# Three-pass split operands for the second stage's input, gate and up projections, softplus per channel block, rings of three

## The chip, the cores and the metric

The kernel runs on one core of a Trainium2 chip. The metric is device time in microseconds (us), the median over several executions. Engines are named as in the profile: PE (matrix multiplies; PEld its weight loads), DVE (vector), ACT (scalar, activation functions), POOL (GpSimd), SP (here only a queue of transfers).

## The reference

Sixteen sequences of 512 positions and 256 features go through four residual blocks. The change concerns the third and fourth.

```python
x = x + hyena(layernorm(x), ...)          # first stage: projection, two long convolutions by DFT
x = x + ffn(layernorm(x), w_gate, w_up, w_down)
x = x + mamba(layernorm(x), W_in, ...)    # second stage begins here
x = x + ffn(layernorm(x), w_gate, w_up, w_down)

def mamba(x):
    xh, z = split(x @ W_in + b_in)                 # 2 x 512 channels
    xh = silu(conv4(xh) + conv_b)
    Bmat = (xh @ W_x + b_x)[..., 16:]              # 16 states
    delta = softplus(xh @ W_dt + b_dt)             # 512 channels
    h[t] = exp(delta[t] * A) * h[t-1] + delta[t] * Bmat[t] * xh[t]
    y[t] = sum over states of h[t] + xh[t] * D
    return (y * silu(z)) @ W_out + b_out
def ffn(x):
    return (silu(x @ wg) * (x @ wu)) @ wd          # 256 -> 768 -> 256
```

## The kernel before

The program has a setup, a first stage (two sequences at a time) that leaves its result in device memory, and a second stage, which takes most of the time. In the setup and in the first stage the projections already multiply split operands: a number is held as a leading part (`hi`) and a remainder (`lo`), both of type F32R, and a product is the sum of three passes, `PASSES = ((0, 0), (0, 1), (1, 0))`. In the second stage all products take plain F32 operands.

Layout in the second stage: channels on the 128 partitions, the 512 positions along a row. The 512 inner channels are four blocks (`KI = 4`), the 768 of the ffn six (`KH = 6`), the 256 features two (`KD = 2`). For each sequence the recurrence runs in 32 units: a unit `u` is one channel block and two of the sixteen states (`GN = 2`). Per unit:

- ACT makes the decay, two `Exp` over 511 positions (`decays`), into one of two buffers in the accumulator memory;
- POOL makes the drive, `b_all * du` (`make_drive`), into a ring of `DRIVES = 4` buffers;
- DVE runs `tensor_tensor_scan` over 1024 elements (`scan_unit`), into a ring of `STATES = 4` buffers;
- PE adds the states up by eight transposes (`sum_states`).

All else is hung into this series of units. `pipeline` walks 32 units per sequence, a sweep; after each unit every engine does the parts whose slot, a number in the tables `PE_AT`, `ACT_AT`, `POOL_AT`, `DVE_AT`, is due. Slots of a sequence run from about -32 (its layer norm, while the sequence before it is scanned) through 0 to 31 (its own scan) to 69 (its ffn, while the next one or two are scanned). So in a sweep in the middle PE does the input projection, convolution and step projection of sequence b+1, the sums of b, and the output projection and ffn of b-1. Each engine works strictly in this written order; semaphores hold it where an operand is late. PE's results go to three work banks (`WORK = 3`), handed out by tables such as `in_bank` and `step_bank`; a tile waits until the last reader of its bank is done.

Names that are used below: `input_proj` (8 tiles of 128 channels, each two multiplies), `gate` and `up` (6 tiles each), `steps` (4 tiles of four multiplies), `b_rows` (the 16 states' input), `output_proj` (4 tiles; its last multiply adds `b_out` with a row of ones), `down`, `turn` (transposes of the normalised input), `turn_y`, `short_conv`.

The step width before: `put_pre` copies the four tiles of `steps` into `delta[p]`; `softplus_exp` then takes `Abs` and `Exp(-x)` of all 2048 columns at once; DVE's `softplus_onep` adds one and keeps what was lost in rounding; ACT's `softplus_log` takes the logarithm; POOL's `softplus_fix` and DVE's `step_size` finish block by block. The compiler places ACT's table loads (Silu, Exp and Ln come from different tables).

The first sequence has nothing ahead of it, so its whole chain, from layer norm to the first scan, stands alone at the head of the second stage.

Of the kernel before, what the change touches and what calls it, by code (L numbers as in the profile page):

```python
# [17 lines left out]
F32 = mybir.dt.float32  # L18
F32R = mybir.dt.float32r
# [23 lines left out]
DRIVES = 4  # L43
STATES = 4
# [35 lines left out]
def build(nc, a, out):  # L80

    ctx = ExitStack()
    with ctx:
# [44 lines left out]
        wg = sb("wg", [P, KD, HID])  # L128
        wu = sb("wu", [P, KD, HID])
# [11 lines left out]
        b_out = sb("b_out", [1, D])  # L141
        ones = sb("ones", [1, P])
# [13 lines left out]
        wg_parts = [sb(f"wg_{part}", [P, KD, HID], F32R, phase1) for part in ("hi", "lo")]  # L156
        wu_parts = [sb(f"wu_{part}", [P, KD, HID], F32R, phase1) for part in ("hi", "lo")]
# [8 lines left out]
        with setup:  # L166
# [9 lines left out]
            wp = sb("wp", [P, KD, E], F32, setup)  # L176
            a_exp = sb("a_exp", [P, KI, NS], F32, setup)
# [25 lines left out]
            def _(sp):  # L203
# [8 lines left out]
                sp.dma_start(bp[:], a["L0_attn_a_proj_b"].partition_broadcast(P)).then_inc(s_load[2], 16)  # L212
                sp.dma_start(w_dt[:], a["L0_attn_b_W_dt"].rearrange("(k p) n -> p k n", p=P)).then_inc(s_load[2], 16)
# [6 lines left out]
            def _(act):  # L220
# [7 lines left out]
                act.dma_start(b_out[:], a["L0_attn_b_b_out"].rearrange("(o n) -> o n", o=1)).then_inc(s_load[4], 16)  # L228
                act.wait_ge(s_aclip, 1)
# [14 lines left out]
                for parts, w in ((wp_parts, wp), (wg_parts, wg), (wu_parts, wu)):  # L244
                    nc.scalar.copy(parts[0][:], w[:]).then_inc(s_high, 1)
# [13 lines left out]
            def _(pool):  # L259
# [4 lines left out]
                nc.gpsimd.memset(ones[:], 1.0).then_inc(s_const, 1)  # L264
# [4 lines left out]
            def _(dve):  # L269
# [14 lines left out]
                for n, (parts, w) in enumerate(((wp_parts, wp), (wg_parts, wg), (wu_parts, wu))):  # L284
# [38 lines left out]
        with work:  # L323
# [185 lines left out]
            def _(act):  # L509
# [35 lines left out]

                stagger(act, front, step, ffn)
# [170 lines left out]
        with work:  # L717
            w_in = sb("w_in", [P, KD, 2 * DI], F32, work)
# [3 lines left out]
            x_t = sb("m_xt", [P, KD, L], F32, work)  # L722
# [24 lines left out]
            w_loaded, xf_loaded = sem("w_in_loaded"), sem("x_front_loaded")  # L747
# [693 lines left out]
```

## Time and profile before

| | |
|---|---|
| median of 3 runs | 3274.25 us (3273.5 to 3274.58) |
| the profiled execution | 3274.1 us, its span 3272.3 us |
| busy in the span | PE 88%, DVE 74%, POOL 56%, ACT 45% |
| second stage | from about 1123 us to the end |
| mean granted clock of PE | 0.949 of full speed |

An engine's busy share is a mean over stages with different limits. The second stage, with its filling at the head, its even middle and its emptying at the tail, is read stretch by stretch; a line such as L1027 is a line of the kernel, and the operand names of a row (`pm` a work bank, `py` the bank of the sums, `pd` the decays, `m_xt` the turned input) are the program's.

### The profile page before, as it was taken

To read this page: it belongs to the slowest core of one execution; us is meant where nothing else is said; L and a number is where in the kernel's file an instruction comes from. 1 tells how busy PE (TensorE), PEld (TensorE's weight loads), DVE (VectorE), ACT (ScalarE), POOL (GpSimd) and SP (SyncE) were. 2 spreads that over 40 slices of the span, in tenths; PEclk is the share of its full clock that TensorE was granted. 3 is DMA by queue.
4 is the path that set the end of the run, shared out by engine and by line. 5 is a ranking of instruction groups with operands and counts; after the bars stand their busy time and mean duration, and the time that the engine had idled before them with its cause. 6 is when DMAs were issued, how large, how long until landed. Compare 5 with 4: busy or idle time off the path is not lost. (4 is left out here: it accounts for less than half of the span.)

```text
span 3272.3 us, 36468 instructions
## 1 busy us (share of the span) xinstructions
PE 2883.2 (88%) x12484; PEld 1970.9 (60%) x12484; DVE 2412.1 (74%) x2776; ACT 1478.6 (45%) x2125; POOL 1838.4 (56%) x968
## 2 busy tenths in 40 slices
PE   3788888888888658799999999999999999999988
PEld 3577677777767425555556656656556556565565
DVE  4787878888887337786876876877867868768782
ACT  2111111111111146476566675675675765665751
POOL 0333323333332136876876776867857758767780
PEclk7899999999999879899999999999999999999989
DMA  3000000000000110110110210210201102101100
GB/s 102 7 20 19 13 13 19 19 13 18 20 13 7 52 52 13 53 53 20 71 53 20 72 53 20 72 46 27 72 18 55 62 11 73 52 20 65 52 14 13
DMA packets 58213, 120.00 MB, mean 37 GB/s; under 512 B 8001, under 2 KB 35650, under 8 KB 58050
## 3 DMA queue, kind: packets, MB, share of 16 engines
q1 hardware_dynamic: 54336, 117.88, 10.3%
q8 instruction: 89, 1.46, 0.2%
q10 hardware_dynamic: 3714, 0.05, 0.1%
q14 instruction: 74, 0.61, 0.1%
HBM read 100.62 MB, written 17.30 MB: 36 GB/s over the span
## 5 line engine op out<-in xcount | busy, mean ns | idle before, releaser
L1336 DVE TENSOR_TENSOR_SCAN state<-pd,drive 128x1024 f32<-128x1024 f32 x512 | 1155.9, 2279 | 343.0 <-ACT pd L1174 265.6
L1290 POOL TENSOR_TENSOR drive<-b_all,du 128x1024 f32<-128x1024 f32 x512 | 1209.1, 2384 | 352.5 <-DVE state L1336 352.5
L1174 ACT ACTIVATE pd<-delta,a_neg 128x511 f32<-128x511 f32 x1024 | 661.2, 682 | 278.4 <-DVE state L1336 276.3
L877 PEld LDWEIGHTS py<-ident,state 128*128 128x128 f32 x4096 | 479.2, 145 | 254.5 <-issue 129.0
L877 PE MATMUL py<-ident,state 128*128 128x128 f32 x4096 | 530.3, 280 | 93.5 <-DVE state L1336 79.4
L561 POOL TENSOR_TENSOR prod<-prod 128x512 f32<-128x512 f32 x128 | 256.1, 2029 | 442.5 <-DVE prod L634 442.5
L1027 PE MATMUL pm<-xh,w_dt 128*128 128x512 f32 x512 | 229.3, 602 | 12.3 <-ACT xh L1206 12.3
L982 PE MATMUL pm<-m_xt,w_in 128*128 128x512 f32 x512 | 237.3, 602 | 2.8 <-ACT m_hidden L1198 2.0
L1002 PE MATMUL pm<-m_hidden,tap_diag 128*128 128x512 f32 x512 | 227.8, 593 | 0.8 <-ACT xh L1202 0.8
L1126 PE MATMUL pm<-wd,m_hidden 128*128 128x256 f32 x768 | 189.9, 405 | 34.5 <-DVE m_hidden L1377 34.5
L520 ACT ACTIVATE gated<-ps 128x512 f32<-128x512 f32 x96 | 57.5, 599 | 310.0 <-PE ps L464 263.5
L526 ACT COPY quarters<-ps 128x512 f32<-128x512 f32 x64 | 37.5, 586 | 341.3 <-PE ps L440 341.3
L1299 POOL TENSOR_TENSOR expo<-onep,expo 128x512 f32<-128x512 f32 x64 | 87.7, 1391 | 183.4 <-ACT onep L1226 183.4
L1126 PEld LDWEIGHTS pm<-wd,m_hidden 128*128 128x128 f32 x768 | 154.0, 206 | 60.3 <-DVE m_hidden L1377 38.2
L1111 PE MATMUL pm<-m_xt,wu 128*128 128x512 f32 x384 | 176.7, 597 | 10.5 <-DVE m_hidden L1377 10.5
L634 DVE TENSOR_TENSOR prod<-quarters,spec 128x1024 f32<-128x1024 f32 x128 | 184.3, 1500 | 0.0
L1086 PE MATMUL pm<-m_xt,wg 128*128 128x512 f32 x384 | 181.4, 604 | 1.4 <-ACT m_xt L1193 0.8
L1027 PEld LDWEIGHTS pm<-xh,w_dt 128*128 128x128 f32 x512 | 96.1, 193 | 134.1 <-issue 134.1
L473 PE MATMUL ps<-wd,hidden 128*128 128x256 f32 x768 | 168.5, 379 | 0.8 <-DVE hidden L661 0.8
L448 PE MATMUL ps<-quarters,dft_inv 128*128 128x256 f32 x512 | 122.2, 393 | 46.7 <-DVE quarters L121 46.7
L473 PEld LDWEIGHTS ps<-wd,hidden 128*128 128x128 f32 x768 | 145.9, 190 | 20.9 <-DVE hidden L661 1.2
L1002 PEld LDWEIGHTS pm<-m_hidden,tap_diag 128*128 128x128 f32 x512 | 93.4, 190 | 102.6 <-issue 100.8
(150 smaller groups left out, 4367.6 us busy)
## 6 DMA issues: line engine op xcount, KB each, us to landing
b_all<-b_mid SPq DMA_DIRECT2D x128, 512.0 KB, 5.7
x_in<-in_L_attn_a_x SPq DMA_DIRECT2D x16, 512.0 KB, 3.2
x_mid<-x_res SPq DMA_DIRECT2D x16, 512.0 KB, 2.6
x_front<-x_mid SPq DMA_DIRECT2D x16, 512.0 KB, 4.4
x_back<-x_mid SPq DMA_DIRECT2D x16, 512.0 KB, 3.9
out_x<-x_back SPq DMA_DIRECT2D x16, 512.0 KB, 3.2
filt<-in_L_attn_a_filter_time SPq DMA_DIRECT2D x1, 1024.0 KB, 12.7
w_dt<-in_L_attn_b_W_dt SPq DMA_DIRECT2D x1, 1024.0 KB, 14.7
```

The source lines that it names most:

```text
L473: mm = nc.tensor.matmul(ps[p][t][:, :D], hidden[:, m, t * P:(t + 1) * P], wd[:, m, :], start=(m == 0), stop=(m == KH - 1))
L561: nc.gpsimd.tensor_tensor(at[:, :, 0:D], at[:, :, 0:D], at[:, :, D:], op).then_inc(spec_summed[p], 1)
L634: nc.vector.tensor_tensor(prod[:, r, 2 * h:2 * h + 2], quarters[:, 2 * h:2 * h + 2], spec[:, s, 2 * h:2 * h + 2, r * D:r * D + 2 * D], ALU ...
L877: mm = nc.tensor.matmul(ps_y[:, t * P:(t + 1) * P], state[u % STATES][:, j, t * P:(t + 1) * P], ident[:], start=(g == 0 and j == 0 and t = ...
L982: mm = nc.tensor.matmul(ps[in_bank[m]][:], w_in[:, k, m * P:(m + 1) * P], x_t[:, k, :], start=(k == 0), stop=(k == KD - 1))
L1002: mm = nc.tensor.matmul(ps[conv_bank[k]][:], tap_diag[:, k, j, :], xh_pad[:, k, j:j + L], start=(j == 0), stop=(j == TAPS - 1))
L1027: mm = nc.tensor.matmul(ps[step_bank[m]][:], w_dt[:, k, m * P:(m + 1) * P], xh[p][:, k, :], start=(k == 0), stop=(k == KI - 1))
L1086: mm = nc.tensor.matmul(ps[gate_bank[m]][:], wg[:, k, m * P:(m + 1) * P], x_t[:, k, :], start=(k == 0), stop=(k == KD - 1))
L1126: mm = nc.tensor.matmul(ps[down_bank[t]][:, :D], hidden[:, m, t * P:(t + 1) * P], wd[:, m, :], start=(m == 0), stop=(m == KH - 1))
L1174: e = nc.scalar.activation(decay[u % 2][:, j, 1:], delta[p][:, k, 1:], ACT.Exp, scale=a_neg[:, k, n:n + 1])
L1290: nc.gpsimd.tensor_tensor(drive[u % DRIVES][:], b_all[:, g * GN:(g + 1) * GN, :], du[:, k, :].unsqueeze(1).to_broadcast([P, GN, L]), ALU.m ...
L1336: nc.vector.tensor_tensor_scan(state[u % STATES][:].rearrange("p g n -> p (g n)"), decay[u % 2][:].rearrange("p g n -> p (g n)"), drive[u ...
```

## The change

- W_in is loaded in the setup, and W_in and b_out are split there into `hi` and `lo` as the other weights already were; the split gate and up weights are kept for the second stage. The plain copies of gate, up and input weights are gone after the setup.
- The turned input is held in two parts: ACT's `put_turned` writes `hi`, a new DVE part `split` writes `lo`. `input_proj`, `gate` and `up` run three passes of two F32R multiplies instead of two F32 multiplies. `b_out` is added by two F32R multiplies.
- Softplus goes per channel block. ACT takes `Abs` straight from the accumulator bank, `Exp`, one-plus (before on DVE) and `Ln` over 512 columns, four times each; `expo` and `onep` become rings of two such blocks, `delta` a single buffer instead of two.
- The rings of drives and of states have three buffers. 32 is no multiple of three, so at a sequence's first two units a buffer comes back after two units (`reuse`).
- ACT's table loads are written by hand: Silu's table before `silu_in` and `silu_gate`, after each the one table that holds Exp and Ln.
- All slots and bank tables are laid out anew, and with them which semaphore a tile waits on.

```diff
-DRIVES = 4
-STATES = 4
+DRIVES = 3
+STATES = 3
-PE_AT = dict(turn0=-29, in_=(-26, -25, -24, -24, -23, -23, -23, -22), conv=(-21, -21, -18, -17), step=(-14, -13, -13, -13), b=-8,
+PE_AT = dict(turn0=-27, in_=(-26, -25, -25, -24, -23, -23, -23, -22), conv=(-21, -21, -18, -17), step=(-14, -11, -7, -2), b=-9,
...
+                sp.dma_start(w_in[:], a["L0_attn_b_W_in"].rearrange("(k p) n -> p k n", p=P)).then_inc(s_load[6], 16)
...
+                act.wait_ge(s_load[6], 16)
+                act.wait_ge(s_load[4], 112)
+                for parts, w in ((wp_parts, wp), (wg_parts, wg), (wu_parts, wu), (w_in_parts, w_in), (b_out_parts, b_out)):
                     nc.scalar.copy(parts[0][:], w[:]).then_inc(s_high, 1)
...
+            def reuse(u, ring):
+
+                return next(d for d in range(1, UNITS) if (u - d) % UNITS % ring == u % ring)
...
-                    for k in range(KD):
-                        mm = nc.tensor.matmul(ps[in_bank[m]][:], w_in[:, k, m * P:(m + 1) * P], x_t[:, k, :],
-                                              start=(k == 0), stop=(k == KD - 1))
+                    for x_part, w_part in PASSES:
+                        if x_part == 1 and m == 0:
+                            pe.wait_ge(xt_low[0], b * KD + KD)
+                        for k in range(KD):
+                            mm = nc.tensor.matmul(ps[in_bank[m]][:], w_in_parts[w_part][:, k, m * P:(m + 1) * P], xt_parts[x_part][:, k, :],
+                                                  start=((x_part, w_part) == PASSES[0] and k == 0),
+                                                  stop=((x_part, w_part) == PASSES[-1] and k == KD - 1))
...
-                    nc.tensor.matmul(ps[out_bank[t]][:, :D], ones[:], b_out[:], start=False, stop=True).then_inc(out_done, 1)
+                    nc.tensor.matmul(ps[out_bank[t]][:, :D], ones[:], b_out_parts[0][:], start=False, stop=False)
+                    nc.tensor.matmul(ps[out_bank[t]][:, :D], ones[:], b_out_parts[1][:], start=False, stop=True).then_inc(out_done, 1)
...
                 def silu_in(b, p):
+                    nc.scalar.preload_act_table_set("silu_and_others")
                     act.wait_ge(conv_put, b * KI + KI)
...
+                    nc.scalar.preload_act_table_set("natural_log_exp_and_others")
...
+                def softplus_exp(b, m):
+                    act.wait_ge(abs_put, b * KI + m + 1)
+                    nc.scalar.activation(expo[m % 2][:], expo[m % 2][:], ACT.Exp, scale=-1.0).then_inc(exp_done, 1)
+
+                def softplus_onep(b, m):
+                    act.wait_ge(exp_done, b * KI + m + 1)
+                    nc.scalar.activation(onep[m % 2][:], expo[m % 2][:], ACT.Identity, bias=1.0).then_inc(onep_done, 1)
...
+                    back = reuse(u, STATES)
+                    if u >= back or not at(b, 0):
+                        dve.wait_ge(y_summed, b * UNITS + u - back + 1)
...
+                def split(b, w):
+                    for k in range(KD):
+                        dve.wait_ge(xt_high[w], b * KD + k + 1)
+                        nc.vector.tensor_tensor(xt_parts[1][:, k, :], ps[turn_bank[w][k]][:], xt_parts[0][:, k, :], ALU.subtract).then_inc(xt_low[w], 1)
+
+                def softplus_lost(b, k):
+                    dve.wait_ge(onep_done, b * KI + k + 1)
+                    nc.vector.scalar_tensor_tensor(onep[k % 2][:], onep[k % 2][:], 1.0, expo[k % 2][:], ALU.subtract, ALU.subtract).then_inc(lost_done, 1)
```

Where instructions moved, place one: PE in a sweep in the middle, around the step projection (`pm<-xh,w_dt`, four multiplies a tile). Before:

```order
L1027 MATMUL pm<-xh,w_dt 128x512 x4
L872 REGISTER_ALU
L877 MATMUL py<-ident,state 128x128 x8
L1014 ISA
L1027 MATMUL pm<-xh,w_dt 128x512 x4
L1021 REGISTER_ALU
L1027 MATMUL pm<-xh,w_dt 128x512 x8
L872 REGISTER_ALU
L877 MATMUL py<-ident,state 128x128 x8
```

The same place in the change:

```order
L1049 MATMUL pm<-xh,w_dt 128x512 x4
L882 REGISTER_ALU
L887 MATMUL py<-ident,state 128x128 x8
L882 REGISTER_ALU
L887 MATMUL py<-ident,state 128x128 x8
L902 ISA
L915 MATMUL pm<-ident,y_t 128x128 x4
L882 REGISTER_ALU
L887 MATMUL py<-ident,state 128x128 x8
L1031 REGISTER_ALU
L1049 MATMUL pm<-xh,w_dt 128x512 x4
```

Three tiles that stood together now stand apart by sums of states; the third and the fourth have moved to units 25 and 30 of the sweep, among the gate and up tiles.

Place two: ACT at the head of the second stage, the first sequence's softplus (`delta<-pm` the step tile's copy, `b_x` the state input). Before:

```order
L1212 ACTIVATE delta<-pm,b_dt 128x512 x4
L1220 ACTIVATE expo<-delta 128x2048
L1222 ACT_TABLE_LOAD
L1222 ACTIVATE expo<-expo 128x2048
L1226 ACT_TABLE_LOAD
L1226 ACTIVATE onep<-onep 128x2048
L1216 ACTIVATE m_norm<-pm,b_x 16x512
L1174 ACT_TABLE_LOAD
L1174 ACTIVATE pd<-delta,a_neg 128x511 x12
```

In the change, up to the state input:

```order
L1252 ACTIVATE delta<-pm,b_dt 128x512
L1255 ACTIVATE expo<-pm,b_dt 128x512
L1259 ACTIVATE expo<-expo 128x512
L1263 ACTIVATE onep<-expo 128x512
L1267 ACTIVATE expo<-expo 128x512
L1252 ACTIVATE delta<-pm,b_dt 128x512
L1255 ACTIVATE expo<-pm,b_dt 128x512
L1259 ACTIVATE expo<-expo 128x512
L1263 ACTIVATE onep<-expo 128x512
L1271 ACTIVATE m_norm<-pm,b_x 16x512
L1267 ACTIVATE expo<-expo 128x512
```

The state input comes after two blocks instead of after all four, and no table load stands inside the chain.

Place three: PE in a sweep in the middle, where the output projection (`z_silu`, `b_out`) meets the first input tiles. Before:

```order
L1058 MATMUL pm<-b_out,ones 128x256
L952 REGISTER_ALU
L982 MATMUL pm<-m_xt,w_in 128x512 x2
L872 REGISTER_ALU
L877 MATMUL py<-ident,state 128x128 x8
```

In the change:

```order
L1082 MATMUL pm<-b_out_hi,ones 128x256
L1083 MATMUL pm<-b_out_lo,ones 128x256
L962 REGISTER_ALU
L998 MATMUL pm<-m_xt_hi,w_in_hi 128x512 x2
L998 MATMUL pm<-m_xt_hi,w_in_lo 128x512 x2
L998 MATMUL pm<-m_xt_lo,w_in_hi 128x512 x2
L882 REGISTER_ALU
L887 MATMUL py<-ident,state 128x128 x8
```

Two F32 multiplies have become six F32R ones, and PE goes from F32 to F32R and back around them.

## Rows read from the trace of the kernel before

**Rows 1.** The page, part 1: busy us (share of the span) and instructions.

```profile
PE 2883.2 (88%) x12484; PEld 1970.9 (60%) x12484; DVE 2412.1 (74%) x2776; ACT 1478.6 (45%) x2125; POOL 1838.4 (56%) x968
```

**Rows 2.** Windows: PE, PEld, DVE, ACT, POOL busy; clock; first, last of six.

```profile
1500.00:1750.00 250.00, 236.88 (x1047) 148.66 (x1046) 189.58 (x154) 161.27 (x227) 183.14 (x91) 0.99 0.14 47
...
2750.00:3000.00 250.00, 236.72 (x1045) 147.21 (x1043) 192.29 (x157) 163.02 (x229) 182.53 (x92) 0.99 0.12 43
```

**Rows 3.** Tile m_hidden, 1990 to 2240 us: ffn SiLU of two sequences.

```profile
L1240 ACT ACTIVATE m_hidden<-m_hidden x2: 2763/2764/2766, 2071.9 to 2198.8; 128x3072 f32<-128x3072 f32 x2
```

**Rows 4.** PE in order of time: start, us, line, operation, count.

```profile
2112.46 2.00 PE L1057 MATMUL pm<-w_out,z_silu 128*128 128x256 f32 x8
2114.39 0.69 PE L1058 MATMUL pm<-b_out,ones 1*128 1x256 f32 x2
2115.01 1.98 PE L982 MATMUL pm<-m_xt,w_in 128*128 128x512 f32 x4
...
2125.39 3.60 PE L982 MATMUL pm<-m_xt,w_in 128*128 128x512 f32 x8
2128.83 1.04 PE L877 MATMUL py<-ident,state 128*128 128x128 f32 x8
```

**Rows 5.** PE in order of time, first stage, split operands after F32 ones.

```profile
728.76 3.72 PE L448 MATMUL ps<-quarters,dft_inv 128*128 128x256 f32 x16 [1.42 <-DVE quarters L121]
732.13 0.81 PE L464 MATMUL ps<-x_t_hi,wg_hi 128*128 128x512 f32 x2
732.78 0.62 PE L464 MATMUL ps<-x_t_hi,wg_lo 128*128 128x512 f32 x2
733.24 0.62 PE L464 MATMUL ps<-x_t_lo,wg_hi 128*128 128x512 f32 x2
```

**Rows 6.** Lines on DVE: count, min/median/max ns; the scan's idle before.

```profile
L1356 DVE TENSOR_SCALAR onep<-expo x16: 1226/1227/1227, 1190.2 to 3071.2; 128x2048 f32<-128x2048 f32 x16
L1358 DVE SCALAR_TENSOR_TENSOR expo<-onep,expo x16: 2291/2292/2293, 1191.5 to 3072.5; 128x2048 f32<-128x2048 f32 x16
L1362 DVE SCALAR_TENSOR_TENSOR delta<-delta,expo x64: 658/1735/1875, 1197.1 to 3095.8; 128x512 f32<-128x512 f32 x64
L612 DVE TENSOR_TENSOR x_t_lo<-ps,x_t_hi x64: 672/682/693, 55.6 to 1088.9; 128x512 fp32r<-128x512 f32 x64
L1336 DVE TENSOR_TENSOR_SCAN state<-pd,drive 128x1024 f32<-128x1024 f32 x512 | 1155.9, 2279 | 343.0 <-ACT pd L1174 265.6 <-issue 44.2 <-POOL drive L1290 25.8
```

**Rows 7.** DVE, POOL and PE in order of time, one sweep in the middle.

```profile
2041.14 8.83 DVE L1336 TENSOR_TENSOR_SCAN state<-pd,drive 128x1024 f32<-128x1024 f32 x4 [6.64 <-ACT pd L1174]
2095.97 13.96 POOL L1290 TENSOR_TENSOR drive<-b_all,du 128x1024 f32<-128x1024 f32 x6
2041.17 10.46 PE L1027 MATMUL pm<-xh,w_dt 128*128 128x512 f32 x24
2100.61 1.97 PE L877 MATMUL py<-ident,state 128*128 128x128 f32 x8 [2.17 <-DVE state L1336]
```

**Rows 8.** ACT in order of time: a table load and the activation behind it.

```profile
2059.68 1.28 ACT L1226 ACT_TABLE_LOAD   x1
2060.97 1.91 ACT L1226 ACTIVATE onep<-onep 128x2048 f32<-128x2048 f32 x1
```

**Rows 9.** Head of the second stage, all engines in order of time.

```profile
1168.77 15.57 PE L1027 MATMUL pm<-xh,w_dt 128*128 128x512 f32 x32 [2.81 <-ACT xh L1206]
1195.65 0.66 ACT L1216 ACTIVATE m_norm<-pm,b_x 16x512 f32<-16x512 f32 x1
1204.50 2.78 POOL L1290 TENSOR_TENSOR drive<-b_all,du 128x1024 f32<-128x1024 f32 x1
1207.31 2.29 DVE L1336 TENSOR_TENSOR_SCAN state<-pd,drive 128x1024 f32<-128x1024 f32 x1 [2.23 <-POOL drive L1290]
```

**Rows 10.** Setup, DVE and the first transfer behind it.

```profile
30.55 1.75 DVE L286 TENSOR_TENSOR wu_lo<-wu,wu_hi 128x1536 fp32r<-128x1536 f32 x1
45.78 0.93 SPq L387 DMA_DIRECT2D x_in<-in_L_attn_a_x  x2
```

More of the change, by code:

```diff
@@ L127, in build @@
         ident = sb("ident", [P, P])
-        wg = sb("wg", [P, KD, HID])
-        wu = sb("wu", [P, KD, HID])
+        wg_parts = [sb(f"wg_{part}", [P, KD, HID], F32R) for part in ("hi", "lo")]
+        wu_parts = [sb(f"wu_{part}", [P, KD, HID], F32R) for part in ("hi", "lo")]
+        w_in_parts = [sb(f"w_in_{part}", [P, KD, 2 * DI], F32R) for part in ("hi", "lo")]
         wd = sb("wd", [P, KH, D])
@@ L140, in build @@
         w_out = sb("w_out", [P, KI, D])
-        b_out = sb("b_out", [1, D])
-        ones = sb("ones", [1, P])
+        b_out_parts = [sb(f"b_out_{part}", [1, D], F32R) for part in ("hi", "lo")]
+        ones = sb("ones", [1, P], F32R)
         neg_half = sb("neg_half", [P, TT])
@@ L176, in build @@
             wp = sb("wp", [P, KD, E], F32, setup)
+            wg = sb("wg", [P, KD, HID], F32, setup)
+            wu = sb("wu", [P, KD, HID], F32, setup)
+            w_in = sb("w_in", [P, KD, 2 * DI], F32, setup)
+            b_out = sb("b_out", [1, D], F32, setup)
             a_exp = sb("a_exp", [P, KI, NS], F32, setup)
@@ L283, in _ @@
                 nc.vector.tensor_scalar(a_neg[:], a_exp[:], -1.0, None, ALU.mult).then_inc(s_const, 1)
-                for n, (parts, w) in enumerate(((wp_parts, wp), (wg_parts, wg), (wu_parts, wu))):
+                for n, (parts, w) in enumerate(((wp_parts, wp), (wg_parts, wg), (wu_parts, wu), (w_in_parts, w_in), (b_out_parts, b_out))):
                     dve.wait_ge(s_high, n + 1)
@@ L721, in build @@
             x_norm = sb("m_norm", [P, TT, D], F32, work)
-            x_t = sb("m_xt", [P, KD, L], F32, work)
+            xt_parts = [sb(f"m_xt_{part}", [P, KD, L], F32R, work) for part in ("hi", "lo")]
             stats = sb("m_stats", [P, 2, TT, 6], F32, work)
@@ L732, in build @@
             z_silu = [sb(f"z_silu{p}", [P, KI, L], F32, work) for p in range(2)]
-            expo = sb("expo", [P, KI, L], F32, work)
-            onep = sb("onep", [P, KI, L], F32, work)
-            delta = [sb(f"delta{p}", [P, KI, L], F32, work) for p in range(2)]
+            expo = [sb(f"expo{n}", [P, L], F32, work) for n in range(2)]
+            onep = [sb(f"onep{n}", [P, L], F32, work) for n in range(2)]
+            delta = sb("delta", [P, KI, L], F32, work)
             du = sb("du", [P, KI, L], F32, work)
@@ L1173, in decays @@
                         n = g * GN + j
-                        e = nc.scalar.activation(decay[u % 2][:, j, 1:], delta[p][:, k, 1:], ACT.Exp, scale=a_neg[:, k, n:n + 1])
+                        e = nc.scalar.activation(decay[u % 2][:, j, 1:], delta[:, k, 1:], ACT.Exp, scale=a_neg[:, k, n:n + 1])
                     e.then_inc(decay_ready, 1)
@@ L1408, in part @@
                         zero_pads(b)
-                    if s == DVE_AT["onep"]:
-                        softplus_onep(b)
+                    for w in range(2):
+                        if s == DVE_AT["split"][w]:
+                            split(b, w)
                     for k in range(KI):
+                        if s == DVE_AT["lost"][k]:
+                            softplus_lost(b, k)
                         if s == DVE_AT["delta"][k]:
-                            step_size(b, p, k)
+                            step_size(b, k)
                     for m in range(KH):
```

285 lines of the change are left out of this document (151 added, 134 removed).

## The prediction

> **What bounds the kernel now.** I read the busy shares first, then the second stage in windows, then one sweep of its middle engine by engine, then its head. Over the span PE is busiest, at 88% [rows 1], but that is a mean over unlike stages. In the six windows of 250 us from 1500 to 3000 us PE is busy some 237 of 250 us at a granted clock of 0.99, DVE 190 and 192 in the first and the last, POOL 183, ACT 161 and 163 [rows 2]. The reader is to see that the windows have the same numbers, so the middle repeats; its period is the distance between two ffn SiLUs, 2198.8 - 2071.9 = 126.9 us a sequence [rows 3]. PE's 94.7% is 120.2 us of it, 6.7 idle.
>
> Within a period the bound changes hands. In the loose part (convolution, step projection) DVE stands still for up to 6.6 us for a decay of ACT, and ACT stands in line behind PE's long runs, such as the 10.5 us of three step tiles [rows 7]. In the tight part (gate, up, down) POOL makes six drives without a gap, 13.96 us, and here it is PE that waits, 2.2 us for a state of DVE [rows 7]. So a microsecond off PE counts fully in the loose part, and in the tight part only as far as DVE and POOL let it.
>
> **The change, step by step.** All per sequence unless said otherwise.
>
> *Tiles in three passes.* Two F32 tiles of the input projection take 2128.83 - 2125.39 = 3.44 us, 1.72 each [rows 4]. A pass of two F32R multiplies of the same size takes 733.24 - 732.78 = 0.46, so three take 1.38 [rows 5]. 8 + 6 + 6 = 20 tiles save 0.34 each: 6.8.
>
> *Going from F32 to F32R.* The first pass behind F32 multiplies took 732.78 - 732.13 = 0.65, 0.19 more [rows 5]. In the written order PE enters F32R 13 times per sequence, 4 of them at the bias; 9 x 0.19 = 1.7 is given back. Without any such cost it would be 0, with all 13 it is 2.5.
>
> *Bias.* Eight F32 records of 256 columns take half of 732.13 - 728.76 = 3.37, 1.69 [rows 5]; ahead of the bias they take 1.93, and the bias itself 0.62 [rows 4]. It thus costs 0.86, of which two plain records would be 0.42; the other 0.44 lies around a multiply with one row. Two F32R multiplies are 0.24 by the pass above, and I keep the 0.44: 0.68. Four tiles save 0.7 (0 if nothing is saved, 2.5 if the gaps go too).
>
> PE's work falls by 6.8 - 1.7 + 0.7 = 5.8.
>
> *DVE.* `split` adds four subtractions like those of the first stage, 0.68 each [rows 6]: 2.7. Softplus loses 1.23 + 2.29 = 3.5 and gains four `softplus_lost` of 512 columns. That form on two SBUF operands took from 0.66 to 1.88, median 1.74, in `step_size` [rows 6]; four are 2.6 to 7.0, I take 4.8: 1.3 more in all. The trace shows why the price is open: the 2048-column form took 2.29 every time, while POOL waited for softplus, and the 512-column one, among POOL's instructions, took three times a quarter of that. The Trainium skill, "SBUF — State Buffer", section "Who interferes with whom", says that a DVE instruction with two SBUF inputs contends with a GpSimd instruction that reads SBUF, and that the loser waits for the whole instruction. The rows agree in kind, and it speaks against cutting softplus up: by it the upper price, 7.0, would be the rule.
>
> One `split` (unit 6) and the new softplus steps fall in the tight part: 1.4 + 1.3 = 2.7; the other `split` (unit 17) lies in the loose part, where DVE waits anyway. I let half of the 2.7 reach the end: 1.4 (0 to 2.7).
>
> *New waits.* PE's third pass of the first input tile and of the first gate tile waits for DVE's `split`, and behind PE's wait stand all later sums. Bounds 0 to 2.3 each, one scan in front of the subtraction [rows 6]; PE mostly lags DVE there, so I take 0.1 each. The ring of three: DVE may be three scans, 6.8 us, ahead of PE's sums. In the new order three PE runs between sums are 7.3 to 7.7 us by the prices above; with the sum behind, 0.9, each can hold DVE 1.5: 0 to 4.6. Before, with 9.1 us of lead, the 10.5 us run of step tiles was the longest, and the change cuts it up. I take 0.
>
> *ACT and POOL.* ACT gets 16 short activations for four long ones and loses two table loads of 1.28 [rows 8], about even, with a third of its time free [rows 2]; if that cover were gone, 16 activations' fixed parts, some 2 us, would be the price. POOL's work is unchanged.
>
> Sum: 5.8 - 1.4 - 0.2 = 4.2 less per sequence. All but the first two sweeps are full; I count 15: 63 us.
>
> *Head.* The first sequence's step projection starts at 1168.77 and takes 15.57, 3.9 a tile; the state input is put at 1195.65, 26.9 later; the first drive follows at 1204.50 and the first scan at 1207.31 [rows 9]. In the change the state input needs two step tiles (7.8), two activations that free its bank (1.4) and its own four multiplies (3.9): 13.1, so 13.8 earlier. The 8.2 from its end to the first drive shrinks by 0 to 3, as less stands ahead on POOL; I take 1. The input tiles come 8 x 0.34 = 2.7 earlier, and Silu's table load, 1.28, now stands in the chain. Sum 16. The row shows a load of 1.28 and the next activation at once behind it [rows 8]. The Trainium skill, "ScalarE: Activation LUTs", "What ACT_TABLE_LOAD costs", adds a drain of about 1.38 to each switch; by that page the head would gain an estimated 15. The trace has no such gap.
>
> *Tail.* The last sequence's 12 gate and up tiles stand nearly alone: 12 x 0.34 = 4.
>
> *Setup.* DVE's three subtractions of 1536 columns end its chain at 1.75 each [rows 10]; W_in's 2048 columns add 2.3 and b_out up to 0.7, and its 1 MB goes ahead of other loads that the copies now wait for. At least 3 later, at most some 6; I take 4, for the first transfer of the first stage at 45.78 follows the setup directly.
>
> First stage: its order is unchanged, and its table loads fall in ACT's waits, so 0.
>
> Sum: 63 + 16 + 4 - 4 = 79 off the profiled execution's 3274.1 (span 3272.3; the runs' median, 3274.25, is the same): **3195 us**, and 3165 to 3225 for this case.
>
> **Rivals.**
> - *A, everything arrives.* The step tiles, spread out, no longer hold ACT and so DVE in the loose part, and PE's idle 6.7 falls by 2 as well. 15 x 7.8 = 117, and 16 at the head: 3141. For it speaks that DVE's wait for decays, 265.6 of 343 us, is the largest [rows 6]; against it, that DVE and POOL have no slack in the tight part.
> - *B, DVE and POOL hold the tight part.* PE's saving counts only in the loose part, where 8 input and 2 gate tiles less their entries and some bias give about 2.7, and the 2.7 of DVE's extra work counts in full: nothing is left per sequence, and the head alone is gained: 3258. For it: POOL without a gap, PE waiting for states [rows 7]. Against it: the tight part also loses a ring's worth of bursts on POOL, since fixes no longer come three at a time. The contention rule of the skill's SBUF page would act here.
> - *C, the rings of three, on the other side.* If each of the three long PE runs costs DVE a whole scan (2.28), 6.8 is lost: 15 x (6.8 - 4.2) = 39 more, less 16: 3297. It decides from 5.7 a sequence on, where the head's 16 and another 6.5 are eaten. Against it: the scan's idle names PE in none of its three releasers shown [rows 6], at a ring of four.
>
> **How the numbers follow.** A measurement of this kernel tells about 0.2%, 6.5 us, from no change. Forecast 0.55; A 0.16; B 0.22, of which 0.03 within 0.2%; C 0.07, of which 0.05 beyond it. So faster 0.90, same 0.05, slower 0.05. The range that leaves out no more than 2 in 10 takes in most of A and B: 3128 to 3262.
>
> **What would show it.** Right: ffn SiLUs 122 to 123 us apart; an input tile at 1.4 us, with 0.2 more behind F32; the first scan 16 us nearer to the stage's start; setup 4 later; PE still at 93% or more of the middle. B: PE below 91%, and its waits for DVE's states grown. C: the scan's idle put down to PE's sums. Wrong, too, if F32R passes in the second stage run at another pitch than in the first, if the granted clock of the middle falls below 0.99, or if the wait on `split` stands before each first tile at its upper bound, 4.6 a sequence, which alone would eat the gain of the middle.

## The result and the profile after

The changed kernel takes 3195.59 us (median of 4 runs, 3193.86 to 3196.43) against 3273.98 (4 runs, 3273.5 to 3274.58) for the kernel before in the same runs: a ratio of 0.976, 95% interval 0.9743 to 0.9777. The profiled execution has a span of 3193.1 us.

The page's first part, busy us with the share of the span; before it is [rows 1]:

```profile
PE 2756.6 (86%) x13124; PEld 2077.0 (65%) x13124; DVE 2497.3 (78%) x2874; ACT 1487.9 (47%) x2293; POOL 1844.0 (58%) x968
```

The middle, 1500 to 3000 us in one window (busy time of PE, PEld, DVE, ACT, POOL; granted clock); before it is [rows 2]:

```profile
1500.00:3000.00 1500.00, 1373.94 (x6926) 995.50 (x6924) 1246.08 (x1031) 1019.96 (x1542) 1136.79 (x560) 1.00 0.13 47
```

The ffn's SiLU in that stretch, its count and first and last start; before it is [rows 3]:

```profile
L1286 ACT ACTIVATE m_hidden<-m_hidden x11: 2771/2777/2787, 1660.8 to 2890.2; 128x3072 f32<-128x3072 f32 x11
```

Eleven SiLUs span ten sequences, (2890.2 - 1660.8) / 10 = 122.9 us each. The same row of the kernel before reads 1690.9 to 2960.2, 126.9, as in [rows 3]; its same window is

```profile
1500.00:3000.00 1500.00, 1423.83 (x6254) 889.14 (x6252) 1150.89 (x937) 973.25 (x1365) 1103.02 (x547) 0.99 0.14 47
```

So per sequence, a window's busy share times the period:

| | period | PE busy | PE idle | DVE busy |
|---|---|---|---|---|
| before | 126.9 | 120.5 | 6.5 | 97.4 |
| after | 122.9 | 112.6 | 10.3 | 102.1 |

PE is busy 7.9 us less, but the period is only 4.0 shorter: 3.9 came back as waiting. That the DVE column rose by 4.7 is the first hint at where. The window is no whole number of periods; counted from SiLU to SiLU the PE columns stay within 0.2, and DVE reads 96.9 and 102.2, a rise of 5.3.

An input tile and the bias, PE in order of time (start, us, line, operation), against [rows 4, 5]:

```profile
2074.32 1.99 PE L1081 MATMUL pm<-w_out,z_silu 128*128 128x256 f32 x8
2076.25 0.38 PE L1082 MATMUL pm<-b_out_hi,ones 1*128 1x256 f32 x1
2076.47 0.28 PE L1083 MATMUL pm<-b_out_lo,ones 1*128 1x256 f32 x1
...
2081.30 0.73 PE L998 MATMUL pm<-m_xt_hi,w_in_hi 128*128 128x512 f32 x2
2081.87 0.62 PE L998 MATMUL pm<-m_xt_hi,w_in_lo 128*128 128x512 f32 x2
2082.33 0.63 PE L998 MATMUL pm<-m_xt_lo,w_in_hi 128*128 128x512 f32 x2
2082.80 0.61 PE L998 MATMUL pm<-m_xt_hi,w_in_hi 128*128 128x512 f32 x2
...
2084.95 0.71 PE L998 MATMUL pm<-m_xt_hi,w_in_hi 128*128 128x512 f32 x2
2085.50 0.62 PE L998 MATMUL pm<-m_xt_hi,w_in_lo 128*128 128x512 f32 x2
```

A pass runs at the first stage's pitch, 0.46. The first pass behind the bias takes 0.57, but the bias is itself F32R now; the one at 2084.95, behind F32 sums of states, takes 0.55. So an entry from F32 costs 0.09 here, not 0.19, and 0.11 is paid behind the bias too. The bias is 1.93 + 0.43 (the tile behind it starts at 2076.68) instead of 1.93 + 0.62.

Where PE waits: five windows of 6 us across the end of the tight part, columns as above.

```profile
2046.00:2052.00 6.00, 6.00 (x33) 5.36 (x32) 5.97 (x8) 2.98 (x5) 6.00 (x4) 1.00 0.00 0
2052.00:2058.00 6.00, 4.42 (x28) 3.61 (x26) 5.59 (x7) 1.85 (x3) 2.82 (x2) 1.00 0.02 4
2058.00:2064.00 6.00, 4.61 (x28) 4.01 (x28) 6.00 (x5) 3.17 (x6) 6.00 (x4) 1.00 0.00 0
2064.00:2070.00 6.00, 3.14 (x27) 2.90 (x28) 6.00 (x8) 5.20 (x10) 6.00 (x5) 1.00 0.31 97
2070.00:2076.00 6.00, 5.48 (x30) 4.03 (x28) 4.92 (x6) 3.54 (x6) 6.00 (x4) 1.00 0.54 169
```

From 2052 to 2070 PE is idle for 5.8 us, more than half of its 10.3, and DVE is busy for 17.6 of the 18. What DVE does ahead of it, in order of time, and PE's longest wait there:

```profile
2047.00 1.38 DVE L1394 BATCH_NORM_STATS2 m_stats<-x_front 128x6 f32<-128x256 f32 x4
2048.41 1.00 DVE L96 TENSOR_TENSOR m_merged<-m_stats 128x4 f32<-128x4 f32 x1
2049.33 1.30 DVE L97 SCALAR_TENSOR_TENSOR m_merged<-m_stats 128x4 f32<-128x4 f32 x1
2050.55 2.39 DVE L98 TENSOR_TENSOR m_merged<-m_stats 128x4 f32<-128x4 f32 x1
...
2058.71 0.40 DVE L1436 TENSOR_TENSOR x_back<-pm,x_back 128x256 f32<-128x256 f32 x1
2059.17 2.86 PE L1162 MATMUL pm<-wd,m_hidden 128*128 128x256 f32 x12 [2.00 <-DVE x_back L1436]
```

Three additions of four columns take 4.7 us; the same additions at 2093.61, while POOL does nothing, take 0.17, 0.16 and 0.16. Behind them come a scan, a step size, another scan, and only then the residual for which PE's fourth down tile stands still for 2.0 us.

The scan's idle time in the middle, whole line of the view by lines (busy, mean ns, idle before, releasers); over the whole run the scan had [rows 6]:

```profile
L1388 DVE TENSOR_TENSOR_SCAN state<-pd,drive 128x1024 f32<-128x1024 f32 x392 | 881.4, 2275 | 168.3 <-issue 115.2 <-PE py L887 42.6 <-ACT pd L1210 7.7
```

Before, ACT's decays were its main releaser (209.8 of 261.5 us in the same window); now PE's sums and "issue" are named. The longest of these stalls, 4.96 us a sequence, lies behind ACT's block of table load, two SiLUs and table load (2119.74 to 2126.05), in which no decay is made.

### The profile page after: what moved, and what is told of

Its sections match the earlier page's. It is cut to its first block and busy times, and to the rows that moved or that the text cites. A ratio compares the mean times of both kernels' runs of the same rounds, so it can differ in the third digit from the quotient of the medians.

```text
span 3193.1 us, 38106 instructions
## 1 busy us (share of the span) xinstructions
PE 2756.6 (86%) x13124; PEld 2077.0 (65%) x13124; DVE 2497.3 (78%) x2874; ACT 1487.9 (47%) x2293; POOL 1844.0 (58%) x968
## 5 line engine op out<-in xcount | busy, mean ns | idle before, releaser
L1341 POOL TENSOR_TENSOR drive<-b_all,du 128x1024 f32<-128x1024 f32 x512 | 1224.1, 2407 | 341.6 <-DVE state L1388 338.1
L887 PEld LDWEIGHTS py<-ident,state 128*128 128x128 f32 x4096 | 472.5, 144 | 218.8 <-DVE state L1388 130.0
L1049 PE MATMUL pm<-xh,w_dt 128*128 128x512 f32 x512 | 241.1, 616 | 36.5 <-ACT xh L1243 36.5
L1162 PE MATMUL pm<-wd,m_hidden 128*128 128x256 f32 x768 | 175.1, 385 | 26.1 <-DVE x_back L1436 25.0
L1162 PEld LDWEIGHTS pm<-wd,m_hidden 128*128 128x128 f32 x768 | 145.6, 193 | 48.8 <-DVE x_back L1436 28.1
L455 PE MATMUL ps<-quarters,dft_inv 128*128 128x256 f32 x512 | 122.7, 395 | 47.2 <-DVE quarters L121 47.2
L1019 PEld LDWEIGHTS pm<-m_hidden,tap_diag 128*128 128x128 f32 x512 | 93.3, 189 | 102.2 <-issue 100.4
L520 ACT CAST x_t_hi<-ps 128x512 fp32r<-128x512 f32 x64 | 35.4, 588 | 262.0 <-PE ps L421 261.9
L121 DVE TENSOR_TENSOR quarters<-fold 128x1024 f32<-128x1024 f32 x128 | 150.9, 1220 | 1.7
L1413 DVE SCALAR_TENSOR_TENSOR onep<-onep,expo 128x512 f32<-128x512 f32 x64 | 113.4, 1772 | 43.2 <-ACT onep L1263 43.2
L455 PEld LDWEIGHTS ps<-quarters,dft_inv 128*128 128x128 f32 x512 | 98.5, 197 | 67.4 <-DVE quarters L121 54.3
```

The lines of the kernel that those rows point to most:

```text
L121: nc.vector.tensor_tensor(quarters[:, 2 * h:2 * h + 2, :], sums[:, 0], sums[:, 1], op).then_inc(done, 1)
L455: mm = nc.tensor.matmul(ps[p][r][:, :D], dft_inv[:, r, cs, :], quarters[:, r, cs * D:(cs + 1) * D], start=(cs == 0), stop=(cs == 1))
L887: mm = nc.tensor.matmul(ps_y[:, t * P:(t + 1) * P], state[u % STATES][:, j, t * P:(t + 1) * P], ident[:], start=(g == 0 and j == 0 and t = ...
L1019: mm = nc.tensor.matmul(ps[conv_bank[k]][:], tap_diag[:, k, j, :], xh_pad[:, k, j:j + L], start=(j == 0), stop=(j == TAPS - 1))
L1049: mm = nc.tensor.matmul(ps[step_bank[m]][:], w_dt[:, k, m * P:(m + 1) * P], xh[p][:, k, :], start=(k == 0), stop=(k == KI - 1))
L1162: mm = nc.tensor.matmul(ps[down_bank[t]][:, :D], hidden[:, m, t * P:(t + 1) * P], wd[:, m, :], start=(m == 0), stop=(m == KH - 1))
```

## Experiments

What is on trial: why PE's 7.9 us gave only 4.0. My theory at first was the prediction's, PE's work less what DVE adds; rivals were the ring of three, the new order as the real source of the gain, and PE's waits wherever they stand. "Period" and the like are worked out as in the table above, from the same two rows; the times are medians, with the ratio to the kernel before.

**How much a microsecond of PE is worth: a pass more, a pass less.**

```
PASSES2 = ((0, 0), (0, 1), (1, 0), (1, 1))    # e1, second stage only
PASSES2 = ((0, 0), (1, 0))                    # e2
```

> The changed kernel with a fourth pass, low by low, in the second stage's input, gate and up tiles: 40 more F32R multiplies of 0.455 us or less each pair, so 20 x 0.455 = 9.1 us more PE work in a sequence; nothing else is touched. Theory (PE is what bounds the middle, DVE and POOL have little slack to give): the 9.1 counts nearly in full, 15 x 9.1 = 137, with 3.6 at the head and 5.5 at the end 3340 us, SiLUs 131 to 132 us apart. Rival (since the change DVE, with its added work and the ring of three, sets the end in the tight part, and PE's 10.3 us of idle time is real slack): the first 4 or 5 us vanish in the idle time, 3270 us or less, SiLUs 127 us apart.

> The changed kernel without the pass of the high input parts by the low weight parts in the second stage's input, gate and up tiles (that part of the products is left out): 9.1 us less PE work in a sequence, DVE, ACT and POOL do what they did. Theory: half of it, some 4.5, still comes through in the parts where PE's runs stand in the way, then DVE and POOL hold: SiLUs 118 us apart, 3120 us. Were PE the only bound: 114 us apart, 3050. Rival (DVE and POOL are the bound already): SiLUs 122 us or more apart, 3180 us or more.

e1: 3292.16 us, 1.0061 (1.0044 to 1.0078); period 129.0, PE 121.9, idle 7.1. Of 9.3 us more work 6.1 came through. e2: 3135.54, 0.9582 (0.9566 to 0.9598); period 119.5, idle 11.7. Of 9.1 less only 3.4 came through. Neither theory of e1 was right: PE's idle time is partly slack. In e2 a part was eaten by the clock; the middle in one window:

```profile
1500.00:3000.00 1500.00, 1353.02 (x6639) 975.57 (x6638) 1280.52 (x1061) 1043.71 (x1579) 1176.38 (x581) 0.95 0.14 51
```

PE is busy 107.8 us a sequence and not 112.6 - 9.1 = 103.5, at a mean granted clock of 0.95. Of the 4.8 us of busy time that it did lose, 3.4 is seven tenths.

**The new order without the passes; the passes in the old order.**

```
e3, after:   for x_part, w_part in ((0, 0),):
                 matmul(..., w_in_parts[0][...].bitcast(F32), xt_parts[0][...].bitcast(F32), ...)
e9, before:  for n in range(3):
                 for k in range(KD): matmul(..., w_in[...], x_t[:, k, :], ...)     # both F32R
```

> The changed kernel with its orders, rings, softplus per block, split and bias as they are, but each of the 20 tiles of the input, gate and up projections as two F32 multiplies of the high parts alone (the low parts are left out of the products): 20 x 0.34 less the entries, some 5.5 us more PE work in a sequence. Theory (the three passes bring the middle's gain, the new order by itself none): 15 x 5.5 and 2.7 at the head and 4 at the end, 3285 us, slower than the kernel before by the extra DVE work and the ring. Rival (the new order, with the step tiles spread out and softplus in blocks, brings it): below 3240 us.

> The kernel before, with its own order, rings of four and softplus in one piece, but with three F32R passes in each of the 20 input, gate and up tiles; all three read the high parts (the low parts are left out and the products come three times), since there is no room for low ones, so no split on DVE either. PE's work falls by 6.8 less some 1 to 1.7 for entries, by 5.1 to 5.8 a sequence, DVE's by nothing. Theory (DVE's added work, split and softplus_lost, takes back about half of what was lost in the new order): without it nearly all counts, some 5 us a sequence, 15 x 5 = 75, and 7 at head and end: 3185 to 3195 us, as fast as the whole change although its head gains nothing. Rival (only some 6 tenths of a microsecond of PE's counts in this pipeline, whatever DVE adds): 3.5 a sequence, 52 and 7: 3210 to 3220 us.

e3: 3261.07 us, 0.9964 (0.995 to 0.9978). e9: 3225.28, 0.9855 (0.984 to 0.987). The SiLU rows, first of e3, then of e9:

```profile
L1287 ACT ACTIVATE m_hidden<-m_hidden x11: 2767/2771/2776, 1675.4 to 2944.3; 128x3072 f32<-128x3072 f32 x11
```

```profile
L1248 ACT ACTIVATE m_hidden<-m_hidden x11: 2774/2778/2782, 1678.4 to 2920.3; 128x3072 f32<-128x3072 f32 x11
```

e3's period is 126.9, as before: PE is busy 1.5 us less and waits 1.4 longer. So the new order, the rings, softplus in blocks and the split bias, taken together with the DVE work that they add, bring nothing in the middle; what the order would bring without that work is not shown. Most of e3's gain is the head's: its first scan starts at 1197.8, 9.5 us earlier than in [rows 9]. e9's period is 124.2: PE's busy time falls by 5.5 and the period by 2.7, though DVE's work is as before (97.2). The theory in e9, that without DVE's added work nearly all would count, fell; the time lies 5 us outside the rival's range as well, but 2.7 of 5.5 is half, and near the rival's six tenths. In either order there is a stretch in which PE waits for others. The granted clock of e9's middle is 0.98 against 0.99 before, so its passes took off somewhat more work than the 5.5 shows.

**The ring of three.**

```
STATES = 4
matmul(..., w_in_hi[:, k, ...], xt_parts[x_part][:, k, :], ...)     # for either w_part
```

> The changed kernel with four state buffers instead of three; for the room the pass of the input projection on the low weights reads the high weights again (the low parts of W_in are left out, same instructions). Theory (the 208.8 us that the scan stands idle are mostly waits for PE's sums through the ring of three, and this is what gives back 3.6 us a sequence): scan idle below 120 us, 1.5 to 3.6 us less in a sequence, 3140 to 3172 us. Rival (the idle time is time in which DVE has nothing to do anyway, or DVE's added work is what is given back): 3190 to 3200 us, the waits only change their names.

3193.86 us, 0.9762 (0.9746 to 0.9778), period 123.1: the rival's numbers. The scan's waits in the middle, in order of their sum:

```profile
DVE state L1389 <- issue: 84.0, 31, 5.0
DVE x_back L1428 <- PE pm L1084: 76.0, 25, 4.9
DVE state L1389 <- ACT pd L1211: 68.9, 36, 3.8
```

The 42.6 us behind PE's sums are gone, and 68.9 behind ACT's decays stand in their place. The rows of the changed kernel named PE's sums truly, and yet the ring costs nothing that the time shows: without that wait there was the next. One thing blurs this: PE's own waits for states fell from 52.6 to 41.0 us in the middle, but it was busy 113.9 us a sequence instead of 112.6, at a granted clock of 0.99 instead of 1.00. A small gain may have gone there; e4's runs lie between 3192.59 and 3194.76.

**PE's wait for the residual, and ACT's block.**

```
e6:  residual4=(66, 68, 68, 68)  ->  (65, 68, 68, 68)
e7:  silu_z(b, p) out of silu_in, as silu_z(b + 2, p) into silu_gate(b, p)
e8:  as e7, and silu=-12  ->  -13
```

> The changed kernel with the first residual of the ffn one unit earlier on DVE, so that PE's fourth down tile no longer waits 2.0 us for it. Theory (DVE holds the tight part; what PE does earlier it waits for again at the next state): the wait turns into waits for states, 3190 to 3198 us. Rival (PE's idle time counts wherever it stands): 15 x 2.0 = 30 less, 3166 us.

> The changed kernel with the SiLU of the z half taken out of ACT's block in the step run (table load, xh, z, table load: 6.3 us in which no decay is made and DVE stands 5.0) and put behind the ffn's SiLU, in the tight part, so that the one block is 1.9 us shorter and the other 1.9 longer. Theory (DVE's stall in the step run is covered by PE's runs, the tight part is what counts): no gain or a loss of up to 1.9 a sequence, 3193 to 3223 us. Rival (DVE's stall in the step run is what makes it late for the tight part): 1 to 1.9 us less in a sequence, 3166 to 3180 us.

> As the run before, and the shortened SiLU block one unit earlier on ACT, ahead of a unit's decays (1.3 us), so that PE's first step tile waits 0.8 us for xh instead of 2.06, and DVE waits 1.3 longer for a decay. Theory (up to the step tiles PE is the bound, so its wait for xh counts): 1.3 a sequence less than the run before, some 20 us. Rival (DVE is the bound from here on): as much more, or the same.

e6: 3235.93 us, 0.9892 (0.9877 to 0.9907), 40 slower than the change, which neither theory had. PE, DVE in order of time:

```profile
2064.99 0.40 DVE L1436 TENSOR_TENSOR x_back<-pm,x_back 128x256 f32<-128x256 f32 x1
2065.13 1.09 PE L887 MATMUL py<-ident,state 128*128 128x128 f32 x8 [0.75 <-DVE state L1388]
2065.30 2.77 DVE L1417 SCALAR_TENSOR_TENSOR delta<-delta,expo 128x512 f32<-128x512 f32 x1
2066.06 2.76 PE L1162 MATMUL pm<-wd,m_hidden 128*128 128x256 f32 x12
...
2070.32 1.09 PE L887 MATMUL py<-ident,state 128*128 128x128 f32 x8 [1.51 <-DVE state L1388]
...
2072.51 1.97 PE L887 MATMUL py<-ident,state 128*128 128x128 f32 x8 [1.09 <-DVE state L1388]
```

The down tile no longer waits, but the step size that follows the residual now starts beside one of POOL's drives and takes 2.77 us instead of 0.67. The states come late one after the other, and then the granted clock falls:

```profile
2067.00:2073.00 6.00, 3.40 (x20) 2.61 (x19) 6.00 (x4) 1.86 (x3) 4.59 (x4) 0.94 0.00 0
2073.00:2079.00 6.00, 4.31 (x20) 3.52 (x19) 6.00 (x9) 5.21 (x10) 6.00 (x4) 0.50 0.24 83
```

At 0.50, the level of 1.2 GHz, the same eight sums take 1.97 us instead of 1.09. The period is 125.7, and by the window from 1500 to 3000 (PE busy 1385.37, clock 0.96) PE is busy 116.1 of it, 3.5 more than in the change, and idle 9.6, 0.7 less. So the loss stands as slower PE work, and not as longer waiting.

e7: 3193.99 us, 0.9761 (0.9748 to 0.9774): no change, as the theory had it. e8: 3223.47, 0.9848 (0.9835 to 0.9862), 29 slower than e7, against its theory: PE's wait for xh fell from 26.8 to 10.3 us in the middle, but DVE's wait for decays rose from 7.9 to 59.2. Of the 2.0 us by which the period grew, 1.4 stand as PE's busy time (113.3 to 114.7), at a granted clock of 0.98 instead of 0.99. How much is DVE's lateness itself and how much the clock is not shown.

**DVE's own time.**

```
e5:   softplus_lost on onep[k % 2][:, 0:1], expo[k % 2][:, 0:1]
e10:  softplus_lost as pool.wait_ge(onep_done, ...); gpsimd.tensor_tensor(onep, onep, expo, subtract)
e11:  moment0=-32  ->  -30
e12:  e11 and e5 together
```

> The changed kernel with softplus_lost on one column instead of 512, and onep put as zero, so that the fix subtracts nothing (the compensation of the rounding of 1 + e is left out); all instructions but those four of DVE are as long as before. DVE loses 4 x 1.7 = 6.8 us in a sequence, PE, ACT and POOL lose nothing. Theory (in the tight part DVE holds PE since the change: PE waited 4.3 us a sequence for states, and softplus_lost among POOL's instructions is why): 2 to 3.6 us less in a sequence, 3141 to 3165 us. Rival (the idle time of PE belongs to ACT's SiLU and to the order of the step tiles; DVE's work is covered): at most 0.5 us a sequence, 3188 to 3197 us.

> The changed kernel with the statistics of the next sequence's input two units later on DVE; in the profile of the change three of their additions of four columns took 1.00, 1.30 and 2.39 us beside POOL's instructions instead of 0.17 each, 4.2 us lost in the tight part. Theory (what DVE loses to POOL in the tight part counts by about a quarter, as 6.8 us of softplus_lost gave 1.7): where the additions get out of POOL's way 1 us a sequence, 3180 us, where they do not, 3190 to 3200 us. Rival (it all fits into idle time): 3190 to 3200 us either way; a loss would be of the kind of the early residual, where one operation more ran into POOL.

> The two edits together: statistics two units later, and softplus_lost on one column (the compensation of the rounding of 1 + e is left out). Theory (DVE's own time in the tight part is still what holds PE there, each microsecond by about a quarter): the gains of 1.9 and 1.7 us a sequence add up nearly, 3135 to 3150 us. Rival (both took the same wait of PE away, the one for the ffn's first residual or the states behind it): no more than the late statistics alone, 3160 to 3168 us.

e5: 3170.04 us, 0.969 (0.9677 to 0.9704). e11: 3165.63, 0.9681 (0.9668 to 0.9695). e12: 3140.88, 0.9596 (0.9583 to 0.961).

The premise of e5 was wrong by more than half. The one-column instruction, its count and min/median/max in ns:

```profile
L1413 DVE SCALAR_TENSOR_TENSOR onep<-onep,expo x51: 150/1240/2275, 1513.6 to 2995.9; 128x1 f32<-128x1 f32 x51
```

One column takes a median of 1.24 us, against 1.77 for 512 columns, and 0.15 at the least: most of the time is a wait and no work. So DVE lost not 6.8 us but 3.0, by its busy time. With that the three runs, e5 and e12 without the compensation of the rounding, compare so:

| | DVE busy a sequence | period | of DVE's saving |
|---|---|---|---|
| e5 | 99.2 (-3.0) | 121.2 (-1.7) | 0.6 |
| e11 | 100.0 (-2.1) | 121.0 (-1.9) | 0.9 |
| e12 | 98.2 (-3.9) | 119.5 (-3.5) | 0.9 |

The windows that this rests on, of e5, e11 and e12:

```profile
1500.00:3000.00 1500.00, 1406.42 (x7017) 1025.00 (x7018) 1226.97 (x1045) 1036.53 (x1566) 1142.69 (x570) 0.98 0.14 50
1500.00:3000.00 1500.00, 1400.31 (x7022) 1018.68 (x7021) 1239.70 (x1046) 1036.49 (x1567) 1157.03 (x570) 0.99 0.14 50
1500.00:3000.00 1500.00, 1405.78 (x7142) 1027.82 (x7142) 1232.64 (x1060) 1044.51 (x1586) 1165.69 (x580) 1.00 0.14 51
```

Counted from SiLU to SiLU, DVE's savings are 3.1, 2.2 and 4.3, and the shares 0.6, 0.9 and 0.8. The gains nearly add up, 1.7 and 1.9 to 3.5, which speaks against both having taken the same wait away. The granted clock has a part in it: for the same work PE is busy 113.7 us a sequence in e5, 113.0 in e11 and 111.9 in e12. And in e11 DVE, the residual and PE, in order of time:

```profile
2039.15 0.40 DVE L1436 TENSOR_TENSOR x_back<-pm,x_back 128x256 f32<-128x256 f32 x1
2039.47 1.39 DVE L1394 BATCH_NORM_STATS2 m_stats<-x_front 128x6 f32<-128x256 f32 x4
2040.89 1.95 DVE L96 TENSOR_TENSOR m_merged<-m_stats 128x4 f32<-128x4 f32 x1
...
2042.76 0.16 DVE L97 SCALAR_TENSOR_TENSOR m_merged<-m_stats 128x4 f32<-128x4 f32 x1
2042.84 0.16 DVE L98 TENSOR_TENSOR m_merged<-m_stats 128x4 f32<-128x4 f32 x1
...
2043.11 2.76 PE L1162 MATMUL pm<-wd,m_hidden 128*128 128x256 f32 x12
```

The additions take 2.3 us instead of 4.7, the residual stands ahead of them, and the fourth down tile waits for nothing. Two things changed here at once, DVE's busy time and the place of the residual, so 0.9 is the price of both together; the residual alone, one unit earlier in e6, had lost. e11 computes everything, and beats both kernels: 30 us below the change and 3.2% below the kernel before.

> The changed kernel with the four softplus_lost of a sequence taken from DVE: ACT subtracts 1 from onep (4 x 0.63 = 2.5 us more there) and POOL subtracts expo (4 x 1.27 = 5.1 us more there); everything is computed as before. DVE loses 4 x 1.77 = 7.1 us. Theory (DVE holds the tight part, POOL has 30 us of idle time a sequence to carry it): up to the 1.7 a sequence of the run with softplus_lost on one column, 3168 to 3185 us. Rival (in the tight part POOL makes drives without a gap, and each microsecond added there delays a scan): 3200 to 3250 us.

e10: 3423.25 us, 1.0455 (1.0431 to 1.048). DVE's work was taken away here too, and it cost 228 us. POOL in the middle, by lines:

```profile
L1355 POOL TENSOR_TENSOR onep<-onep,expo 128x512 f32<-128x512 f32 x43 | 55.0, 1280 | 263.9 <-ACT onep L1268 263.9
```

43 times POOL stands for ACT's onep, 6.1 us each, with the drives behind it in its queue. I had priced four instructions of 1.27 and not the wait that came with them: four waits are 24.5 us a sequence, the instructions 5.1. The period is 138.3, 15.4 more than in the change; 8.8 of that stand as PE's busy time, at a granted clock of 0.93 in the middle, and 6.5 as its waiting.

## Why the prediction was right, and where its steps were not

The time, 3195, came out to the microsecond, and so nearly did the period, 122.9 where 122.7 was forecast. The kind of account was right: three passes take work off PE (e3 against the change), part of it comes back, and the head gains, 12.6 us of it even without the passes (e3, from 1125.92 to its first scan). That the number fits so closely is luck: two terms of the middle were wrong, and cancelled.

- **PE's work: mis-sized, 5.8 forecast, 7.9 measured.** The tiles and entries were close: 20 x 0.34 less nine entries at 0.09 to 0.11 is 5.9, where 5.1 stood. The bias gave its 0.7. The missing term stands in the ffn's down tiles: a multiply of theirs took 412 ns on the mean before and 384 after, 48 a sequence, 1.3 us. The tiles themselves were not changed, and their median is 379 ns in both; it is the granted clock. The kernel before, two down tiles in order of time and the window around the start of the second:

```profile
2094.30 2.76 PE L1126 MATMUL pm<-wd,m_hidden 128*128 128x256 f32 x12
2102.37 3.47 PE L1126 MATMUL pm<-wd,m_hidden 128*128 128x256 f32 x12
2100.00:2104.00 4.00, 3.39 (x13) 3.10 (x14) 4.00 (x5) 3.41 (x7) 4.00 (x3) 0.57 0.01 2
```

  PE had waited 2.17 us for a state there, and the eight sums between, 1.97 us long, are in [rows 7]. The prediction took the clock as the same before and after. That it falls there seldom in the change goes with the order (the mean is 381 in e3, 412 in e9, the median 379 in both); what in the order does it is not shown.
- **What comes back: mis-sized, 1.6 forecast (half of DVE's 2.7 and the new waits), 3.9 measured.** DVE gained 4.7 a sequence (5.3 from SiLU to SiLU), 4.0 were forecast: the four `softplus_lost` took 7.3 us, 1.82 on the mean, where 4.8 was chosen and 7.0 was the upper bound, and other instructions gave a part of it back, as `m_shift`, 0.64 before and 0.26 after, two a sequence. The step that failed is "I let half of the 2.7 reach the end". In e5, e11 and e12 six to nine tenths of DVE's microseconds reach the end of the sequence, and in e9 PE's saving is halved even with DVE as it was. The price of DVE's work is thus nearer to rival B than to the forecast, but B's outcome, nothing left in the middle, did not come. Of B's signs, PE's waits for states did grow, from 17.3 to 52.6 us in the middle, and PE below 91% just failed to show (91.6%), as did mine, 93% or more.
- **The ring of three at 0:** right in the time, by e4; rival C is out, though the trace names PE's sums as C said it would. The wait on `split` is small, too: PE's waits for x_lo sum to 1.4 us in the whole second stage.
- **Rival A** is out: PE's idle grew by 3.9 instead of falling by 2. DVE's waits for decays shrank as A said, to 7.7 us in the middle, but the stall behind ACT's SiLU block stayed under another name.
- **Head: 16 forecast, 15.9 measured, from other terms, and so by luck.** From the first transfer of the stage (1122.82 before, 1127.06 after) to the first scan it was 84.5 and is 68.6. All engines in order of time, against [rows 9]:

```profile
1171.06 9.99 PE L1049 MATMUL pm<-xh,w_dt 128*128 128x512 f32 x16 [4.09 <-ACT xh L1243]
...
1186.49 0.68 ACT L1271 ACTIVATE m_norm<-pm,b_x 16x512 f32<-16x512 f32 x1 [2.37 <-PE pm L1056]
...
1193.04 2.60 POOL L1341 TENSOR_TENSOR drive<-b_all,du 128x1024 f32<-128x1024 f32 x1 [2.78 <-DMA b_all<-b_mid]
...
1195.67 2.29 DVE L1388 TENSOR_TENSOR_SCAN state<-pd,drive 128x1024 f32<-128x1024 f32 x1 [2.24 <-POOL drive L1341]
```

  The two step tiles and the state input took 15.4 and not 13.1: PE had waited 4.09 for xh, and the granted clock was 0.50 from 1171 to 1175. The way from there to the first drive gave 2.3 where 1 stood, the input tiles and table load about 1.9 where 1.4 stood: 11.5 + 2.3 + 1.9 is the 15.9, with rounding.
- **Setup: 4 forecast, 4.24 measured** (the stage's first transfer above). **Tail: 4 forecast, 6.6 measured** (last scan to the end, 76.6 and 70.0 us).

The contention rule of "SBUF — State Buffer", "Who interferes with whom", of the Trainium skill was given the weight of an upper bound; the trace agrees with it: `softplus_lost` with two SBUF inputs took 1.26 to 2.80 us in the middle and 0.69 alone at the head (1180.28), while the ffn's product, of the same size and with one input in PSUM, took 657 to 692 ns in all 72 cases.

What stays open: why e9's old order gives only half of its passes back was not taken apart further; its largest waits of PE are for the ffn's products on DVE, 62 us in the middle. Why PE waits longer in some orders at the same work, and why the clock falls in one and not in the next, is known only case by case; in e6, e8 and e10 the clock's part was not separated by a run from that of the wait ahead of it.

## What to carry to other kernels

Ask of each stretch which engine holds it, and price a microsecond there and not by the engine that is busiest over the span: here PE was busy 92%, a microsecond of its busy time was worth 0.5 to 0.7 (e9, e1, e2), and one of DVE, busy 83%, 0.6 to 0.9. Read the granted clock beside the waits: an instruction that took longer may be the same work at the lower level (the down tiles). A named wait is no price: take it away and see whether the time falls or the wait changes its name (the ring, e4), and count what stands behind an instruction in the queue to which you move it (e10). Where small vector instructions share a stretch with GpSimd, moving some of them by a few microseconds can be worth as much as making others smaller (30 us in e11, 26 in e5).

## What the runs showed of the hardware

- An instruction of DVE on two SBUF operands beside POOL costs a wait that did not depend on its size here: one column took a median of 1.24 us and up to 2.28 (e5), four columns up to 2.39, with 0.15 to 0.17 alone; 512 columns took a median of 1.77, and 0.69 alone, so that the wait is some 1.1 us for one column and for 512. The Trainium skill, "SBUF — State Buffer", "Who interferes with whom", calls the port pair that DVE shares with GpSimd an exclusive lock. The waits shown here are up to 2.2 us, and one of POOL's drives takes 2.4, so the trace agrees.
- Less work on PE, or more waiting, can cost clock. In e6, where the states come late, the mean granted clock of the middle is 0.96, against 1.00 in the change. In e2, PE in 6 us windows about the step tiles:

```profile
1724.00:1730.00 6.00, 4.88 (x33) 3.88 (x31) 6.00 (x5) 5.53 (x8) 5.01 (x3) 1.00 0.01 3
1730.00:1736.00 6.00, 4.49 (x7) 1.98 (x8) 1.30 (x2) 5.97 (x6) 3.88 (x2) 0.72 0.00 0
```

  PE stood 2.63 us for xh there, ran the step tile in 5.37 us, where the change took 3.67 after a wait of 2.06, and was back at 1.00 in the next window.
